# A graph network in fp32 on one core: the second experts put beside the attention's gathers, both expert stages on one loop body, and at most two indirect transfers in flight

## The chip, the cores and the metric

The kernel runs on one core of one Trainium2 chip. The metric is the device time in microseconds (us) of one execution; the median of three runs is given. A profile is one execution taken by the hardware profiler. The engines are PE (matmuls, with PEld for its weight loads), DVE (vector), ACT (activation), POOL (GpSimd, which here issues every indirect DMA) and SP (which here issues the plain DMAs). PSUM is the memory PE writes to, SBUF the memory all engines share.

## What is computed

3,125 nodes of 256 features pass four layers, each added to its input:

```python
x = x + _L0_gnn_ref(_layernorm(x), edge_index, edge_attr_128, ...)       # softmax over 53,125 edges
x = x + _L0_ffn_ref(_layernorm(x)[None], ...)[0]                         # 8 experts, sum of the top 2
x = x + _L1_gnn_ref(_layernorm(x), edge_index, edge_weight, ...)         # weighted sum over edges, batch norm
x = x + _L1_ffn_ref(_layernorm(x)[None], ..., L1_ffn_edge_index)[0]      # 4 experts, gated by graph attention
```

An expert is `gelu(x @ W1[e] + b1[e]) @ W2[e] + b2[e]` with 256 inputs, 512 hidden units and 256 outputs, and each node adds its gate times that. In the first expert layer the gate is a mask of the two best scores of a matmul. In the second one it is a softmax over the two best of four scores, and the scores come from an attention over 32,768 edges and the nodes' own loops: every edge gathers a row of its source node (16 features and 8 attention terms), a softmax over each node's incoming edges weighs them, and a layer norm of the sums gives the scores. The experts' outputs before the gate don't depend on that attention.

## The kernel before, in words

Nodes lie in 25 tiles of 128 (`NT`), taken in `OUT` = 5 groups of `U` = 5. The program is a chain of stages; inside a stage each engine has its own instruction stream, and semaphores order them. At the end of a stage all engines meet. Three stages matter here.

**The f0 stage.** `emit_experts` runs the 8 experts of the first expert layer densely, over all nodes. PE's loop goes over pairs of experts and its body holds 10 steps (2 experts by 5 groups). A step is 16 *up* matmuls of 320 columns (L767, two halves of a group's 640 nodes in two PSUM banks) and 20 *down* matmuls of 256 columns (L752); the downs of a step are issued after the ups of the next one, so that ACT's Gelu (L783) has a step's time. An fp32 matmul shows as two instructions in the profile, so a step has 32 ups and 40 downs. DVE adds each down result, times its gate, to `x` (L800); before that it adds the output biases `b2` times the gate for all experts and tiles (L792). SP loads two experts' weights ahead into two sets of buffers, and each expert's first bias with them. Beside all this POOL puts sorted edge records into DRAM: 112 scatters `sb` (records of the attention's edges) and 416 scatters `sc` (records of the next layer's edges). In `Scatter.run` POOL copies a record column to one of eight slots (L949), waits for its copy, and issues the indirect DMA (L953); a slot is used again when the scatter eight earlier has landed. When all have landed SP reads the sorted records back, and the stage ends.

**The gate stage.** `emit_routing` issues 281 gathers on POOL (L1339), each of 128 rows of 24 floats, up to 16 in flight, into `land` (128 partitions by 281 slots by 24 floats). When all are there, DVE does the softmax by scans along the slots, copying the weighed terms into `state`, which has the slots innermost, and writing the result back to `land` (L1379 to L1431). SP writes `land` to DRAM, 25 gathers pick the nodes' sums (L1346), and DVE makes the gate `gate1`.

**The f1 stage.** `emit_experts` runs the 4 experts of the second expert layer with that gate, and then `x` is stored to `out`.

A third set of scatters, `sa`, lies in an earlier stage (the edge scores): there ACT fills the eight slots (L922) once the scatter that used the slot before has landed, and POOL issues (L938). That stage is not touched.

## Time and profile before

| | us |
|---|---|
| median of 3 runs (4731.6 to 4739.14) | 4732.95 |
| the profiled execution's own time | 4733.81 |
| its span, first to last instruction | 4732.0 |
| busy: PE / DVE / ACT / POOL | 2613.5 / 1511.1 / 717.9 / 2053.9 |

No engine is busy for much over half of the span (PE 55%, POOL 43%, DVE 32%, ACT 15%), so a total says little: each stage has an engine of its own that sets its end. Busy times are therefore read stage by stage, and a wait is read at the instruction that ends the stage. A group's mean duration can exceed its busy time by its count, since instructions of an engine overlap a little.

### The profile page before, as it was taken

What the parts mean: (1) busy time and instruction counts of PE and PEld (TensorE: products, weight loads), DVE (VectorE), ACT (ScalarE), POOL (GpSimd) and SP (SyncE); (2) the same over time, 40 slices, a digit from 0 to 9 for tenths busy, and PEclk for the clock granted to TensorE, in tenths of its full rate; (3) what the DMA queues carried; (4) which work ended last, traced back from release to release, by engine and by line L of the source; (5) the groups of instructions that cost most, each with busy time, mean ns of one, the idle gap of its engine ahead of it and who ended that gap; (6) DMA issues with size and microseconds to landing.
All of it is one profiled execution on the core that took longest, in us unless ns stands there. A gap on an engine that the chain in (4) does not pass through costs nothing. (4 is left out here: it accounts for less than half of the span.)

```text
span 4732.0 us, 46888 instructions
## 1 busy us (share of the span) xinstructions
PE 2613.5 (55%) x10550; PEld 1812.0 (38%) x10551; DVE 1511.1 (32%) x3656; ACT 717.9 (15%) x2517; POOL 2053.9 (43%) x2454
## 2 busy tenths in 40 slices
PE   3194269566665515599999100677667520002898
PEld 3053169233333304477777100433333320001676
DVE  5941012665665485511111000322222310035211
ACT  1063100232222202011111000111111110000111
POOL 0004620465665502755565655266666147741000
PEclk8555555566566556799999555666666655556999
DMA  2021033222222300010000000233333101001000
GB/s 71 10 71 58 22 128 153 65 78 76 78 80 74 80 0 27 1 18 10 10 20 1 1 1 8 65 87 89 90 89 86 27 8 10 9 5 54 9 9 27
DMA packets 125166, 213.75 MB, mean 45 GB/s; under 512 B 56225, under 2 KB 83190, under 8 KB 122806
## 3 DMA queue, kind: packets, MB, share of 16 engines
q0 software_dynamic: 75808, 125.28, 10.8%
q1 hardware_dynamic: 49302, 87.79, 5.5%
q8 instruction: 27, 0.44, 0.0%
q14 instruction: 29, 0.24, 0.0%
HBM read 197.42 MB, written 15.52 MB: 45 GB/s over the span
## 5 line engine op out<-in xcount | busy, mean ns | idle before, releaser
L496 POOL DMA_INDIRECT a0rows<-table,a0idx x462 | 476.4, 1031 | 517.1 <-ACT a0idx L481 404.4
L496 POOL DMA_INDIRECT a1rows<-table,a1idx x444 | 421.9, 950 | 326.0 <-ACT a1idx L481 187.0
L953 POOL DMA_INDIRECT erecords<-sc_slot x416 | 408.4, 982 | 330.2 <-POOL sc_slot L949 313.0
L526 PE MATMUL a1ps<-a1rows,a1w 128*128 128x256 f32 x888 | 433.3, 612 | 187.8 <-DMA a1rows<-table,a1idx 122.9
L526 PE MATMUL a0ps<-a0rows,a0w 128*128 128x257 f32 x924 | 424.4, 596 | 167.9 <-ACT a0w L696 80.6
L752 PE MATMUL f0dn<-f0w,f0hid 128*128 128x256 f32 x1600 | 353.3, 380 | 60.4 <-DVE k_x L800 60.4
L1339 POOL DMA_INDIRECT gt_land<-table_gat,gt_source x281 | 279.7, 995 | 225.4 <-DVEq L1368 140.0
L526 PEld LDWEIGHTS a1ps<-a1rows,a1w 128*128 128x128 f32 x888 | 213.7, 282 | 407.4 <-issue 293.9
L526 PEld LDWEIGHTS a0ps<-a0rows,a0w 128*128 128x128 f32 x924 | 229.0, 282 | 359.6 <-issue 173.9
L938 POOL DMA_INDIRECT records<-sa_slot x176 | 171.3, 973 | 445.1 <-ACT sa_slot L922 390.3
L767 PE MATMUL f0up<-k_xnT,f0w 128*128 128x320 f32 x1280 | 353.6, 435 | 12.9 <-DMA f0b<-in_f_b 12.9
L752 PEld LDWEIGHTS f0dn<-f0w,f0hid 128*128 128x128 f32 x1600 | 305.0, 191 | 106.3 <-DVE k_x L800 60.8
L767 PEld LDWEIGHTS f0up<-k_xnT,f0w 128*128 128x128 f32 x1280 | 245.1, 192 | 111.8 <-issue 15.1
L800 DVE SCALAR_TENSOR_TENSOR k_x<-f0dn,k_gate,k_x 128x256 f32<-128x256 f32 x200 | 96.5, 484 | 573.0 <-PE f0dn L752 540.4
L1503 PE MATMUL gt_psT<-k_ident,gt_tail 128*4 128x128 f32 (+1 forms) x3 | 1.1, 378 | 431.0 <-DVEq L1354 431.0
L565 DVE TENSOR_SCALAR a1w<-k_iota,k_elane,k_eweight 128x128 f32<-128x128 f32 x444 | 144.5, 366 | 288.1 <-PE a1ps L526 180.8
L767 PE MATMUL f1up<-k_xnT,f1w 128*128 128x320 f32 x640 | 178.0, 437 | 79.1 <-DMA f1b<-in_f_b 79.1
L783 ACT ACTIVATE f0hid<-f0up,f0b 128x640 f32<-128x640 f32 x160 | 127.2, 795 | 616.8 <-PE f0up L767 611.4
L382 PE MATMUL es_ps<-k_we_attn,es_ea 128*128 128x1 f32 x832 | 179.5, 345 | 63.0 <-issue 49.3
L125 PE MATMUL l2tp<-k_ident,l2xn 128*128 128x128 f32 x50 | 12.0, 426 | 366.3 <-DVE l2xn L91 366.3
L382 PEld LDWEIGHTS es_ps<-k_we_attn,es_ea 128*128 128x128 f32 x832 | 181.7, 330 | 61.6 <-issue 47.5
L953 POOL DMA_INDIRECT records<-sb_slot x112 | 159.7, 1426 | 85.0 <-POOL sb_slot L949 81.9
(382 smaller groups left out, 3612.7 us busy)
## 6 DMA issues: line engine op xcount, KB each, us to landing
es_ea<-in_eaT SPq DMA_DIRECT2D x16, 1664.0 KB
es_lane<-lane_row SPq DMA_DIRECT2D x16, 832.0 KB
so_rowl<-glane_row SPq DMA_DIRECT2D x32, 256.0 KB
f0w<-in_f_W SPq DMA_DIRECT2D x16, 512.0 KB
a0rows<-table,a0idx POOLq DMA_INDIRECT x462
a1rows<-table,a1idx POOLq DMA_INDIRECT x444
erecords<-sc_slot POOLq DMA_INDIRECT x416
table<-k_tbl SPq DMA_DIRECT2D x10, 650.0 KB, 3.4
```

Source lines behind the costliest of these rows:

```text
L125: ins = nc.tensor.transpose(tp[:, i % SLOTS, k * P:(k + 1) * P], xn[:, i, k * P:(k + 1) * P], S.ident[:])
L382: nc.tensor.matmul(ps[i][:, 2, c:c + 1], ea[:, i, c * P:(c + 1) * P], S.we_attn[:, 0:1], start=True, stop=True)
L496: pool.indirect_dma_start(rows[:, i, 0:TW], None, table, bass.IndirectOffsetOnAxis(ap=idx[:, i:i + 1], axis=0)).then_inc(gathered[i], 16)
L526: nc.tensor.matmul(sum_of(t), w[:, i, :], rows[:, i, 0:width], start=False, stop=False).then_inc(agg_done, 1)
L565: nc.vector.tensor_scalar(w[:, i, :], S.iota[:, 0:P], S.elane[:, bass.ds(c + i, 1)], S.eweight[:, bass.ds(c + i, 1)], ALU.is_equal, ALU.mu ...
L752: ins = nc.tensor.matmul(down[r % 4][:, 0:D], hid[s % 2][:, k, :, :].rearrange("p a n -> p (a n)")[:, j * P:(j + 1) * P], w2[s // OUT][:, ...
L767: ins = nc.tensor.matmul(up[q % 2][:, a, 0:HALF], w1[e][:, k, m * P:(m + 1) * P], S.xnT[:, k, col:col + HALF], start=(k == 0), stop=(k == ...
L783: nc.scalar.activation(hid[s % 2][:, m, :, :], up[m % 2][:, :, 0:HALF], ACT.Gelu, bias=bias1[s // OUT][:, m:m + 1]).then_inc(hid_ready, 1)
L800: nc.vector.scalar_tensor_tensor(S.x[:, t * D:(t + 1) * D], down[r % 4][:, 0:D], gate[:, t, bass.ds(o * 2 + s // OUT, 1)], S.x[:, t * D:(t ...
L938: pool.indirect_dma_start(self.rec_dram, bass.IndirectOffsetOnAxis(ap=self.slot[:, i, 0:1], axis=0), self.slot[:, i, 1:self.rec.shape[2]], ...
L953: pool.indirect_dma_start(self.rec_dram, bass.IndirectOffsetOnAxis(ap=slot[:, i, 0:1], axis=0), slot[:, i, 1:R + 1], None).then_inc(self.p ...
L1339: pool.indirect_dma_start(land[:, j, :], None, S.table_gat, bass.IndirectOffsetOnAxis(ap=source[:, j:j + 1], axis=0)).then_inc(gathered[la ...
```

## The change

`emit_experts` gets a PE loop over experts and, inside it, one over the 5 groups, with a body of one group: 8 up products (a group's 640 nodes in parts of 384 and 256 columns), then its 20 downs. The weights in use stand in one fixed pair of buffers; the next expert's are loaded beside them and copied over, `w1` by DVE and `w2` by ACT. All experts' first biases come in one DMA. The `b2` adds are made group by group ahead of the group's own adds.

`DirectScatter` takes the place of `Scatter` in the f0 stage: it is written out in full, takes offsets and records straight from the record array, without slots or copies, and before a scatter waits until the one two earlier has landed (`FLIGHT`). The 281 gathers get the same wait.

`emit_routing` and the second `emit_experts` become `emit_gate_and_experts`. The 4 experts run there at the start, without their gate: DVE adds `b2` to each down result and keeps it in `y` (the last expert's in `xnT`). POOL's gathers are issued in the same stage. After the gate is made DVE adds gate times `y` to `x`, group by group, and each group is stored as soon as it is done. The arrays of the edge layers are freed before this stage, temporaries share an arena with the weights, and `state` is gone: the scans run in place in `land`, where neighbours along the slots lie 96 bytes apart.

```diff
+    PER = 2 * KH
+    HALVES = ((0, 3), (3, U))
...
+        w1, next1 = sb("w1", [P, KD, H0], F32), sb("w1n", [P, KD, H0], F32)
+        w2, next2 = sb("w2", [P, KH, D], F32), sb("w2n", [P, KH, D], F32)
+        bias1, bias_now = sb("b1", [P, n_experts, KH], F32), sb("b1now", [P, KH], F32)
+        hid = [sb(f"hid{i}", [P, KH, (b - a) * P], F32) for i, (a, b) in enumerate(HALVES)]
         b2_rows = sb("b2", [P, n_experts, D], F32)
...
+        up = [ctx.enter_context(nc.psum_tensor(f"{tag}up{i}", [P, 512], F32)) for i in range(2)]
+        down = [ctx.enter_context(nc.psum_tensor(f"{tag}dn{i}", [P, 512], F32)) for i in range(U)]
...
+        def add_tiles(v, e, g):
+            x_of = lambda j: S.x[:, bass.ds(g * (U * D) + j * D, D)]
+            gate_of = lambda j: gate[:, bass.ds(g * U + j, 1), bass.ds(e, 1)].rearrange("p a b -> p (a b)")
+            for j in range(U):
+                nc.vector.scalar_tensor_tensor(x_of(j), b2_rows[:, bass.ds(e, 1), :].rearrange("p a d -> p (a d)"), gate_of(j),
+                                               x_of(j), ALU.mult, ALU.add)
+            v.drain()
+            for j in range(U):
+                v.wait_ge(down_done, U + (e * OUT + g) * U + j + 1)
+                nc.vector.scalar_tensor_tensor(x_of(j), down[j][:, 0:D], gate_of(j), x_of(j), ALU.mult, ALU.add).then_inc(added, 1)
...
+            load(0)
+            load2(0)
+            with nc.allow_non_contiguous_dma(reason="biases, one element to a partition"):
+                sp.dma_start(bias1[:], b1.rearrange("e (k p) -> p e k", p=P)).then_inc(small, 16)
+            sp.dma_start(b2_rows[:], b2.unsqueeze(0).to_broadcast([P, n_experts, D])).then_inc(small, 16)
+            with sp.Fori(1, n_experts) as e:
+                sp.wait_ge(live1, e)
+                load(e)
+                sp.wait_ge(live2, e)
+                load2(e)
...
+            pe.sem_inc(down_done, U)
+            with nc.Fori(0, n_experts, engines=[pe.engine], head_slot={pe.engine: 0}) as e:
+                with pe.Fori(0, OUT) as g:
+                    turn = e * OUT + g
+                    pe.wait_ge(live1, e + 1)
+                    for half, (a, b) in enumerate(HALVES):
+                        size = (b - a) * P
+                        for m in range(KH):
+                            q = half * KH + m
+                            pe.wait_ge(hid_ready, turn * PER + q + 1)
+                            for k in range(KD):
+                                ins = nc.tensor.matmul(up[q % 2][:, 0:size], w1[:, k, m * P:(m + 1) * P],
+                                                       S.xnT[:, k, bass.ds(g * (U * P) + a * P, size)],
+                                                       start=(k == 0), stop=(k == KD - 1))
+                            ins.then_inc(up_done, 1)
+                    pe.wait_ge(live2, e + 1)
+                    for half, (a, b) in enumerate(HALVES):
+                        pe.wait_ge(hid_ready, turn * PER + (half + 1) * KH + 2)
+                        for j in range(a, b):
+                            pe.wait_ge(added, turn * U + j + 1)
+                            for k in range(KH):
+                                ins = nc.tensor.matmul(down[j][:, 0:D], hid[half][:, k, (j - a) * P:(j - a + 1) * P],
+                                                       w2[:, k, :], start=(k == 0), stop=(k == KH - 1))
+                            ins.then_inc(down_done, 1)
 
...
+            act.sem_inc(hid_ready, 2)
+            act.wait_ge(small, 32)
+            with act.Fori(0, n_experts) as e:
+                act.wait_ge(down_done, U + e * NT)
+                act.wait_ge(arrived2, e * 16 + 16)
+                nc.scalar.copy(w2[:], next2[:]).then_inc(live2, 1)
+                nc.scalar.copy(bias_now[:].unsqueeze(1), bias1[:, bass.ds(e, 1), :])
+                act.drain()
+                with act.Fori(0, OUT) as g:
+                    turn = e * OUT + g
+                    for half, (a, b) in enumerate(HALVES):
+                        act.wait_ge(down_done, turn * U + b)
+                        for m in range(KH):
+                            q = half * KH + m
+                            act.wait_ge(up_done, turn * PER + q + 1)
+                            nc.scalar.activation(hid[half][:, m, :], up[q % 2][:, 0:(b - a) * P], ACT.Gelu,
+                                                 bias=bias_now[:, m:m + 1]).then_inc(hid_ready, 1)
 
...
+            def weights_over(e):
+                v.wait_ge(up_done, e * (OUT * PER))
+                v.wait_ge(arrived1, e * 16 + 16)
+                nc.vector.tensor_copy(w1[:], next1[:]).then_inc(live1, 1)
+
+            v.sem_inc(added, U)
+            v.wait_ge(arrived1, 16)
+            nc.vector.tensor_copy(w1[:], next1[:]).then_inc(live1, 1)
+            v.wait_ge(small, 32)
+            with v.Fori(0, n_experts - 1) as e:
+                with v.Fori(0, OUT - 1) as g:
+                    add_tiles(v, e, g)
+                weights_over(e + 1)
+                with v.Fori(OUT - 1, OUT) as g:
+                    add_tiles(v, e, g)
+            with v.Fori(n_experts - 1, n_experts) as e:
+                with v.Fori(0, OUT) as g:
+                    add_tiles(v, e, g)
...
-                nc.gpsimd.tensor_copy(slot[:, i:i + 1, :], self.rec[:, bass.ds(count, 1), :]).then_inc(self.copied, 1)
-                count = pool.snap(o * 8 + i + 1)
-                pool.wait_ge(self.copied, 1)
-                pool.wait_ge(self.copied, count)
-                pool.indirect_dma_start(self.rec_dram, bass.IndirectOffsetOnAxis(ap=slot[:, i, 0:1], axis=0),
-                                        slot[:, i, 1:R + 1], None).then_inc(self.put[i], 16)
...
+        R = self.rec.shape[2]
+        for c in range(self.first, self.last):
+            turn, lane = divmod(c - self.first, 8)
+            if c - self.first >= FLIGHT:
+                earlier, its_lane = divmod(c - self.first - FLIGHT, 8)
+                pool.wait_ge(self.put[its_lane], 16 * (earlier + 1))
+            pool.indirect_dma_start(self.rec_dram, bass.IndirectOffsetOnAxis(ap=self.rec[:, c + 1, 0:1], axis=0),
+                                    self.rec[:, c + 1, 1:R], None).then_inc(self.put[lane], 16)
+
...
+        y = sb("y", [P, (NE1 - 1) * NT * D], F32)
...
             pool.wait_ge(unpacked, 1)
             for j in range(J):
                 turn, lane = divmod(j, GRING)
-                if turn:
-                    pool.wait_ge(gathered[lane], 16 * turn)
+                if j >= FLIGHT:
+                    earlier, its_lane = divmod(j - FLIGHT, GRING)
+                    pool.wait_ge(gathered[its_lane], 16 * (earlier + 1))
                 pool.indirect_dma_start(land[:, j, :], None, S.table_gat,
                                         bass.IndirectOffsetOnAxis(ap=source[:, j:j + 1], axis=0)).then_inc(gathered[lane], 16)
...
+            def take_tiles(e, g):
+                for j in range(U):
+                    v.wait_ge(down_done, U + (e * OUT + g) * U + j + 1)
+                    nc.vector.tensor_tensor(y[:, bass.ds(e * (NT * D) + g * (U * D) + j * D, D)], down[j][:, 0:D],
+                                            b2_rows[:, bass.ds(e, 1), :].rearrange("p a d -> p (a d)"), ALU.add).then_inc(taken, 1)
+
...
+            for g in range(OUT):
+                for j in range(U):
+                    v.wait_ge(down_done, U + ((NE1 - 1) * OUT + g) * U + j + 1)
+                    nc.vector.tensor_tensor(last_y(g * U + j), halves(down[j][:, 0:D]), halves(b2_rows[:, NE1 - 1, :]),
+                                            ALU.add).then_inc(taken, 1)
+            v.drain()
+            nc.vector.tensor_copy(start, flag[:])
...
                 h = f // HC if f < HW else f - HW
-                nc.vector.tensor_tensor_scan(state[:, f, :], decay[:, h, :], state[:, f, :], 0.0, ALU.mult, ALU.add)
+                nc.vector.tensor_tensor_scan(land[:, :, f], decay[:, h, :], land[:, :, f], 0.0, ALU.mult, ALU.add)
...
+            for g in range(OUT):
+                for e in range(NE1):
+                    for t in range(g * U, (g + 1) * U):
+                        x_of = halves(S.x[:, t * D:(t + 1) * D])
+                        y_of = last_y(t) if e == NE1 - 1 else halves(y[:, (e * NT + t) * D:(e * NT + t + 1) * D])
+                        nc.vector.scalar_tensor_tensor(x_of, y_of, S.gate1[:, t, e:e + 1], x_of, ALU.mult, ALU.add)
+                    v.drain()
+                v.sem_inc(tiled, 1)
...
+            for g in range(OUT):
+                sp.wait_ge(tiled, g + 1)
+                last = min((g + 1) * U, NT - 1)
+                sp.dma_start(out[g * U * P:last * P, :].rearrange("(t p) d -> p t d", p=P), x3[:, g * U:last, :]).then_inc(done, 16)
+            sp.dma_start(out[rows:N, :], x3[0:N - rows, NT - 1, :]).then_inc(done, 16)
+            sp.wait_ge(done, 16 * (OUT + 1))
...
-            beside = (Scatter(nc, S, "sb", recg, rec_dram, EARLY, GREC, S.rec_sb, stage),
-                      Scatter(nc, S, "sc", rece, erec_dram, 0, NC, S.erec_sb, stage))
+            beside = (DirectScatter(nc, S, "sb", recg, rec_dram, EARLY, GREC, S.rec_sb),
+                      DirectScatter(nc, S, "sc", rece, erec_dram, 0, NC, S.erec_sb))
...
-                emit_routing(nc, S, A)
-            emit_experts(nc, S, "f1", A, NE1, S.gate1)
...
+            emit_gate_and_experts(nc, S, A, out)
```

## Rows read from the trace of the kernel before

**Rows 1.** Busy time by stage: f0 experts, tail, aggregation, gathers, gate, f1 experts.

```profile
core 0: us, PE busy (x) PEld busy (x) DVE busy (x) ACT busy (x) POOL busy (x), PEclk, DMA share, GB/s
1855.00:2618.00 763.00, 695.24 (x2880) 550.08 (x2880) 176.60 (x401) 128.46 (x161) 474.66 (x720) 0.95 0.06 13
2618.00:2957.00 339.00, 0.00 (x0) 0.00 (x0) 0.00 (x0) 0.00 (x0) 197.85 (x337) 0.51 0.02 3
2957.00:3836.00 879.00, 580.82 (x1388) 328.11 (x1388) 247.32 (x708) 118.90 (x535) 421.92 (x444) 0.62 0.27 72
3836.00:4203.00 367.00, 0.00 (x0) 0.00 (x0) 1.73 (x5) 0.42 (x1) 279.69 (x281) 0.50 0.10 10
4203.00:4341.00 138.00, 2.59 (x9) 0.82 (x9) 79.38 (x127) 5.18 (x6) 23.64 (x25) 0.50 0.08 27
4341.00:4732.00 391.00, 349.90 (x1440) 276.27 (x1440) 88.13 (x201) 64.80 (x81) 0.00 (x0) 0.95 0.07 21
```

**Rows 2.** The scatters of the f0 stage by line: ns least/median/most, first and last start.

```profile
L953 POOL DMA_INDIRECT erecords<-sc_slot x416: 979/982/991, 2127.3 to 2947.2; - x139
L953 POOL DMA_INDIRECT records<-sb_slot x112: 963/966/7170, 1856.7 to 2125.3; - x112
```

**Rows 3.** Groups by line: POOL's copy of a record ahead of each scatter.

```profile
L949 POOL COPY sc_slot<-k_rece 128x4 int32 (+1 forms) x416 | 81.2, 195 | 2.0
```

**Rows 4.** Timeline, end of the f0 stage: start, duration, [idle before <-releaser].

```profile
2947.16 0.98 POOL L953 DMA_INDIRECT erecords<-sc_slot  x1 [0.76 <-POOL sc_slot L949]
...
2957.24 0.14 DVE L1627 MEMSET k_tbl<- 128x100 f32 x1 [339.39 <-PEq L1525]
```

**Rows 5.** Timeline, f0 stage: one run of bias adds on DVE, two scatters in it.

```profile
1875.60 9.99 DVE L792 SCALAR_TENSOR_TENSOR k_x<-f0b,k_gate,k_x 128x256 f32<-128x256 f32 x25 [0.50 <-issue]
...
1876.89 1.22 POOL L953 DMA_INDIRECT records<-sb_slot  x1 [0.76 <-POOL sb_slot L949]
...
1879.26 7.16 POOL L953 DMA_INDIRECT records<-sb_slot  x1 [0.76 <-POOL sb_slot L949]
```

**Rows 6.** Timeline, edge-score stage: scatters of a ring of eight, ACT's refills.

```profile
394.61 1.31 POOL L938 DMA_INDIRECT records<-sa_slot  x1 [368.48 <-ACT sa_slot L922]
...
401.34 0.19 ACT L922 COPY sa_slot<-k_recg 128x2 int32 x1 [6.90 <-DMA records<-sa_slot]
...
540.28 0.96 POOL L938 DMA_INDIRECT records<-sa_slot  x1 [0.30 <-ACT sa_slot L922]
541.54 0.96 POOL L938 DMA_INDIRECT records<-sa_slot  x1 [0.31 <-issue]
...
542.53 0.19 ACT L922 COPY sa_slot<-k_recg 128x2 int32 x1 [1.09 <-DMA records<-sa_slot]
```

**Rows 7.** Timeline of PE: first down matmuls of f0, two steps' downs of f1.

```profile
1949.42 3.78 PE L752 MATMUL f0dn<-f0w,f0hid 128*128 128x256 f32 x8 [60.40 <-DVE k_x L800]
...
4526.23 17.43 PE L752 MATMUL f1dn<-f1w,f1hid 128*128 128x256 f32 x80
```

**Rows 8.** The gathers by line and in the timeline, from DVE's drain to DVE's first reader.

```profile
L1368 DVEq DRAIN  x1: 494/494/494, 3835.2 to 3835.2; - x1
...
3836.00 0.95 POOL L1339 DMA_INDIRECT gt_land<-table_gat,gt_source  x1 [139.99 <-DVEq L1368]
...
L1339 POOL DMA_INDIRECT gt_land<-table_gat,gt_source x281: 941/947/1401, 3836.0 to 4200.0; - x141
...
4203.23 2.95 DVE L1379 TENSOR_TENSOR gt_best<-gt_land,gt_start 128x1124 f32<-128x1124 f32 x1 [365.33 <-DMA gt_land<-table_gat,gt_source]
```

**Rows 9.** Groups by line: DVE in the gate stage, the operations moved onto `land`.

```profile
L1431 DVE SCALAR_TENSOR_TENSOR gt_land<-gt_best,gt_init,gt_state 128x281 f32<-128x281 f32 x20 | 14.2, 927 | 0.1
L1420 DVE TENSOR_TENSOR_SCAN gt_state<-gt_decay,gt_state 128x281 f32<-128x281 f32 x20 | 12.8, 718 | 0.1
L1413 DVE TENSOR_TENSOR gt_state<-gt_land,gt_mass 128x4496 f32<-128x4496 f32 x1 | 11.3, 11347 | 0.0
```

**Rows 10.** Timeline, last add of the kernel; DMA issues by line, KB and us to landing.

```profile
4716.27 0.48 DVE L800 SCALAR_TENSOR_TENSOR k_x<-f1dn,k_gate,k_x 128x256 f32<-128x256 f32 x1 [1.24 <-PE f1dn L752]
...
f1b<-in_f_b SPq DMA_DIRECT2D x4, 2.0 KB, 4.9
```

More of the change, by code:

```diff
@@ L965, in finish, with __init__, run @@
             sp.wait_ge(self.put[i], 16 * (self.last - self.first))
+        if self.rec_sb is not None:
+            rows = self.rec_dram[0:P * self.rec_sb.shape[1], :]
+            sp.dma_start(self.rec_sb[:], rows.rearrange("(p c) r -> p c r", p=P)).then_inc(self.back, 16)
+            sp.wait_ge(self.back, 16)
+class DirectScatter:
+    def __init__(self, nc, S, tag, rec, rec_dram, first, last, rec_sb=None):
+        self.nc, self.rec, self.rec_dram, self.rec_sb = nc, rec, rec_dram, rec_sb
+        self.first, self.last = first, last
+        self.back = S.sem(tag + "_back")
+        self.put = [S.sem(f"{tag}_put{i}") for i in range(8)]
+    def run(self, pool):
+        R = self.rec.shape[2]
[6 more added lines that the diff above has]
+                                    self.rec[:, c + 1, 1:R], None).then_inc(self.put[lane], 16)
+    def finish(self, sp):
+        for i in range(8):
+            sp.wait_ge(self.put[i], 16 * ((self.last - self.first) // 8))
         if self.rec_sb is not None:
@@ L1298, in emit_routing @@
     var_in, rooted, dz, de = (sem("gt_" + n) for n in ("var", "root", "dz", "de"))
+    arrived1, arrived2, small, live1, live2 = (sem("f1_" + n) for n in ("w1", "w2", "small", "live1", "live2"))
+    up_done, hid_ready, down_done, taken, tiled, done = (sem("f1_" + n) for n in ("up", "hid", "down", "taken", "tiled", "out"))
     J, H = GJ, HEADS
+    PER = 2 * KH
+    HALVES = ((0, 3), (3, U))
+    W1, b1, W2, b2 = A["f1_W1"], A["f1_b1"], A["f1_W2"], A["f1_b2"]
     with ExitStack() as ctx:
@@ L1430, in _ @@
                 h = f // HC if f < HW else f - HW
-                nc.vector.scalar_tensor_tensor(land[:, :, f], best[:, h, :], init[:, f:f + 1], state[:, f, :], ALU.mult, ALU.add)
+                nc.vector.scalar_tensor_tensor(land[:, :, f], best[:, h, :], init[:, f:f + 1], land[:, :, f], ALU.mult, ALU.add)
             v.drain().then_inc(kept, 1)
@@ L1500, in _ @@
         def _(pe):
+            pe.sem_inc(down_done, U)
+            with nc.Fori(0, NE1, engines=[pe.engine], head_slot={pe.engine: 0}) as e:
+                with pe.Fori(0, OUT) as g:
+                    turn = e * OUT + g
+                    pe.wait_ge(live1, e + 1)
+                    for half, (a, b) in enumerate(HALVES):
+                        size = (b - a) * P
+                        for m in range(KH):
+                            q = half * KH + m
+                            pe.wait_ge(hid_ready, turn * PER + q + 1)
+                            for k in range(KD):
+                                ins = nc.tensor.matmul(up[q % 2][:, 0:size], w1[:, k, m * P:(m + 1) * P],
+                                                       S.xnT[:, k, bass.ds(g * (U * P) + a * P, size)],
+                                                       start=(k == 0), stop=(k == KD - 1))
+                            ins.then_inc(up_done, 1)
+                    pe.wait_ge(live2, e + 1)
+                    for half, (a, b) in enumerate(HALVES):
+                        pe.wait_ge(hid_ready, turn * PER + (half + 1) * KH + 2)
+                        for j in range(a, b):
+                            pe.wait_ge(taken, turn * U + j + 1)
+                            for k in range(KH):
+                                ins = nc.tensor.matmul(down[j][:, 0:D], hid[half][:, k, (j - a) * P:(j - a + 1) * P],
+                                                       w2[:, k, :], start=(k == 0), stop=(k == KH - 1))
+                            ins.then_inc(down_done, 1)
             for round_, n in enumerate((H, H, GW)):
```

272 lines of the change are left out of this document (126 added, 146 removed).

## The prediction

> **What bounds the kernel now.** I read the busy times by stage first. In the f0 stage PE is busy for 695 of 763 us and DVE and PE are done at 2618; then come 339 us in which nothing but POOL works [rows 1]. The scatters by line say why: the last of 416 starts at 2947.2 [rows 2], and DVE's next work is at 2957.24, 10.1 us later [rows 4]. So f0 is set by POOL's 528 scatters, not by its matmuls. A scatter takes POOL 0.97 to 0.98 us, but they start 1.97 us apart: (2947.2 - 2127.3) / 415 [rows 2]; the rest is the 0.195 us copy [rows 3] and 0.76 us from the copy to the transfer [rows 4].
>
> In the gather stage nothing but POOL works for 367 us; then DVE makes the gate for 138 us; then PE runs the f1 experts for 350 of 391 us while POOL does nothing [rows 1]. These three follow each other, though only the last adds need the gate.
>
> The reader is to see three stretches with one engine at work each: 339, 367 and 391 us. The profiled execution took 4733.8 us against a median of 4733.0, so sums made on it need no correction. A difference under 0.2% (9 us) could not be told from no change.
>
> **f0, the scatters.** Copy and wait for the copy go. What is left is POOL's own pitch. In the edge-score stage POOL issues without a copy of its own, 541.54 - 540.28 = 1.26 us apart, 0.96 at work and 0.30 between [rows 6]. 112 x 1.265 + 416 x (0.98 + 0.30) = 675 us.
>
> The new wait can hide under that pitch or not. Queued behind it on POOL are only later scatters; SP's read-back and the stage's end wait for those. In the edge-score stage ACT's copy k+8 waits for scatter k: the one issued at 540.28 lets ACT start at 542.53, 2.25 us later [rows 6]. A scatter two pitches on is due after 2.53 us, plus nothing if POOL restarts 0.28 us or less after the landing. The first gather starts at 3836.00, 0.31 us after the drain it waited for ended (3835.2 + 0.494) [rows 8]; the loop over slots needs 0.76 us after its copy [rows 4], but with register arithmetic between, which the written-out code has not. I take 0.3: the wait costs next to nothing. At 0.76 the pitch is (2.25 + 0.76) / 2 = 1.50.
>
> DVE can hold POOL up. While DVE runs 25 adds with both tensors in SBUF (L792, 9.99 us), the first scatter takes 1.22 us and the second 7.16, to beyond the run's end [rows 5]. Over the eight runs `sb` lost (2125.3 - 1856.7) - 111 x 1.92 = 55 us [rows 2]. The same 200 adds now come as 40 runs of 5, 2.1 us each. If a run only stretches its first scatter by 0.25, that is 10 us; if each blocks in full, 83. I take 40, between. Adds from PSUM (L800) are not in that account: beside them `sc` stays within 979 to 991 ns [rows 2].
>
> The Trainium skill (SBUF — State Buffer, "Who interferes with whom") has a vector instruction with two SBUF inputs hold the shared port for that one instruction. By it a scatter would wait out one add of 0.48 us at most, 19 us in all, and the total would be 21 us lower; the 7.16 us row, many adds long, speaks against that.
>
> Transfers of SP delay landings too: the first scatter, issued behind a large load, let ACT go on only after 6.73 us [rows 6], 4.2 us beyond the free 2.53. f0 has 16 weight loads, a fifth the size each: 16 x 2 = 30 us, between 0 and 16 x 4.2 = 67. Eight copies of `w1` on DVE, about 1 us each, add 6.
>
> Sum: 675 + 40 + 30 + 6 = 751. From 1856 the last scatter starts near 2606 instead of 2947: **-341 us**, unless PE ends later.
>
> **f0, PE.** A step's matmul columns are the same: 5,120 up and 5,120 down, 17.25 us (two steps' downs take 17.27 [rows 7], ups as long); 40 of them are 690. The 60.4 us in which PE waited for the 200 bias adds [rows 7] go, as 5 adds of 2 us lie under a step. Added: ACT's first Gelu waits for all biases in one DMA, 4,096 single elements where 512 landed in 4.9 us [rows 10], say 12 us later than now (0 to 25); at each new expert ACT copies `w2` before its Gelu while PE has two up products (2.6 us) to run: 0.3 us x 8. The old order put a step of matmuls between up and down; now Gelu of the second part runs under the first three downs (5.2 us), so I charge nothing; without that cover 1 us a step. A loop edge charges nothing either: the 80 downs across the old edge run 17.43 us without a gap [rows 7]; one without cover would be late by 1 us a step, too. PE ends at 2618 - 60 + 14 = 2572, 34 us ahead of POOL. That bounds the gain at 372.
>
> **The gathers.** POOL's pitch was (4200.0 - 3836.0) / 280 = 1.30 us. The last one's data let DVE start 4203.23 - 4199.98 = 3.25 us after its issue [rows 8], 16 semaphores being passed in between, so the landing is some 2.75. With 0.31 to restart the pitch is 3.06 / 2 = 1.53: 281 x 1.53 = 430, against 364: +66. Both ends: no change (0), and (3.25 + 0.31) / 2 = 1.78 (+136). Eight weight loads at 2 us and DVE's copies add 19: **+85**. Late next: DVE's first read of `land`, at 4288.
>
> **The f1 experts.** 20 steps are 345 us, from 3836 with some 20 us of loading and biases to about 4205, hidden under gathers that end at 4288; without that cover each us of PE counts in full. DVE takes 100 down results in that time, one per 3.5 us, and the adds from PSUM did not disturb POOL above.
>
> **After the gathers.** The gate chain of 138 us [rows 1] stays. Of it 20 scans move from contiguous `state` (0.64 us each) to `land`. L1431 already writes `land` at 0.71 us each, and L1413 reads it at 2.5 ns an element [rows 9]. If a strided read and a strided write overlap, this costs 4 us; if they add, the scans, L1413 and L1431 together cost 36. I take **+8**. Then 100 adds in runs of 5: 0.48 + 4 x 0.40 and 0.40 for the drain, 2.48 x 20 = 50 us. The last store is 565 KB instead of 3,125 KB; the tail after the last add was 4732.0 - 4716.75 = 15.2 us [rows 10]; I take 6 (3 to 15). The old stretch from 4341.4 to the end was 390.6: 56 - 391 = **-335**.
>
> **Sum.** -341 + 85 + 8 - 335 = -583: 4733.8 - 583 = 4151, or **4150 us**.
>
> **Rivals.**
> (a) Gathers land in time, at the floor of 1.25 to 1.30: -66, 4085 us. For it: scatters do (2.25 us). Against: 3.25 us, less seven semaphores passed. The Trainium skill (DMA: Bandwidth & Descriptors, "Anatomy of one DMA — SWDGE (gpsimd) path") gives about 2.0 us fixed, most of it the write receipt, slowest from HBM; by it gathers into SBUF would land before scatters, and the total would be this rival's. The two rows here stand the other way round.
> (b) The wait on two in flight takes the place of the copy's wait: POOL restarts 0.76 us after a landing. Scatters at 1.50 (528 x 0.22 = +116), gathers at (3.25 + 0.76) / 2 = 2.0 (+132): about 4400 us.
> (c) Slower, by the same place: the bound of two decides alone if landing and restart together reach about 4.1 us for all 809 transfers, a pitch p with 528 x (p - 1.28) + 281 x (p - 1.53) = 583, p = 2.08. At the 6.73 us row's latency, p = 3.4: 5200 us. For it: that row [rows 6]. Against: it stands beside far larger loads than these stages have, and later in the same stage it is 2.25.
> (d) PE at half clock. Expert stages were granted 0.95, the aggregation 0.62 at two thirds busy [rows 1]. If shorter loops opened gaps, f0's 690 would be 1380, and the time some 5000 us. Nothing in the steps opens such gaps.
>
> **Chances.** Forecast 70%, (a) 12%, (b) 12%, (c) 3%, (d) 2%, none visible 1%. Faster 0.94, same 0.01, slower 0.05. The range: low end PE-bound f0 (-31), gathers at the floor (-66) and no strided cost (-8), 4040; high end DVE blocking in full (+43), loads (+37), strides (+28), gathers at 1.78 (+70) would be 4330 if all came; I stop at 4310.
>
> **What would show it.** Right: scatter starts 1.27 to 1.30 us apart and the last near 2606; f0 PE without the 60 us wait; gathers 1.5 apart, f1 matmuls inside them; 100 adds in 50 us at the end. Wrong: idle time before scatters or gathers over 0.5 us with a DMA as releaser; scatters of 2 us at each run of adds; PE gaps between a step's ups and downs; scans above 1 us.

## The result and the profile after

The changed kernel takes 4954.2 us (median of 8 runs, 4939.0 to 4961.0) against 4732.3 us before (8 runs, 4726.6 to 4746.0): a ratio of 1.0462, 95% interval 1.0446 to 1.0479. It is **4.6% slower**, where a gain of 12% was forecast. The profiled execution took 4965.4 us, its span 4963.5.

Busy times by stage of the changed kernel, columns as in [rows 1]: f0 while GpSimd scatters, the rest of f0, tail and aggregation, the gathers, the rest of f1, the gate, the last adds. PEclk is the granted share of TensorE's full clock.

```profile
core 0: us, PE busy (x) PEld busy (x) DVE busy (x) ACT busy (x) POOL busy (x), PEclk, DMA share, GB/s
1874.00:2633.00 759.00, 219.28 (x646) 145.44 (x646) 39.10 (x87) 41.38 (x77) 521.51 (x528) 0.60 0.04 7
2633.00:3199.00 566.00, 544.32 (x2235) 421.83 (x2234) 145.28 (x323) 137.70 (x260) 0.00 (x0) 0.97 0.04 11
3199.00:4076.00 877.00, 575.51 (x1388) 325.20 (x1388) 246.17 (x706) 118.52 (x535) 421.92 (x444) 0.63 0.27 72
4076.00:4459.00 383.00, 92.52 (x224) 55.28 (x224) 6.87 (x17) 14.64 (x27) 265.62 (x281) 0.55 0.12 16
4459.00:4763.00 304.00, 284.93 (x1172) 221.60 (x1173) 36.50 (x84) 74.15 (x140) 0.00 (x0) 0.96 0.02 7
4763.00:4913.00 150.00, 12.30 (x54) 9.04 (x53) 89.05 (x137) 7.42 (x9) 23.62 (x25) 0.55 0.07 25
4913.00:4963.50 50.50, 0.00 (x0) 0.00 (x0) 41.57 (x101) 0.00 (x0) 0.00 (x0) 0.50 0.19 64
```

The scatters are as quick as forecast, but beside them TensorE gets through 646 of its 2,880 matmuls in 759 us, where it had run all of them in 763 [rows 1]. When the last scatter is out, it does the other 2,235 in 566 us, at a granted clock of 0.97. The gathers of f1 show the same: 224 matmuls in 383 us beside them, 1,172 in 304 us behind them.

Scatters and gathers of the changed kernel by line (ns least/median/most, first and last start), for [rows 2] and [rows 8]:

```profile
L990 POOL DMA_INDIRECT erecords<-k_rece x416: 954/962/1910, 2068.4 to 2631.3; - x139
L990 POOL DMA_INDIRECT records<-k_recg x112: 953/962/1238, 1874.6 to 2067.1; - x112
...
L1419 POOL DMA_INDIRECT gt_land<-table_gat,gt_source x281: 939/946/955, 4076.5 to 4457.5; - x141
```

TensorE's groups by line, with busy time and mean ns of one, then the idle time before them and its releasers; f0's two, then f1's:

```profile
L773 PE MATMUL f0up<-k_xnT,f0w 128*128 x1280 | 402.9, 470 | 464.5 <-issue 445.3 <-DVE f0w L817 12.2 <-ACT f0hid L805 7.0
L783 PE MATMUL f0dn<-f0w,f0hid 128*128 128x256 f32 x1600 | 373.3, 391 | 101.6 <-issue 92.6 <-ACT f0hid L805 9.0
...
L1646 PE MATMUL f1up<-k_xnT,gt_arena 128*128 x640 | 205.0, 475 | 259.3 <-issue 174.2 <-ACT gt_arena L1622 70.1 <-DVE gt_arena L1463 15.0
L1656 PE MATMUL f1dn<-gt_arena 128*128 128x256 f32 x800 | 188.3, 392 | 58.8 <-issue 47.7 <-ACT gt_arena L1622 11.1
```

In f0 nearly all of the idle time is "issue" (538 of 566 us), in f1 222 of 318: the profile names no releaser for it, which does not say that there was none. The timeline has the shape of it, where [rows 7] has 80 matmuls in a row:

```profile
2254.76 0.80 PE L773 MATMUL f0up<-k_xnT,f0w 128*128 x1 [2.00 <-issue]
2258.26 0.80 PE L773 MATMUL f0up<-k_xnT,f0w 128*128 x1 [2.70 <-issue]
2335.91 2.93 PE L773 MATMUL f0up<-k_xnT,f0w 128*128 x4 [76.85 <-issue]
2347.11 2.92 PE L773 MATMUL f0up<-k_xnT,f0w 128*128 x4 [8.27 <-issue]
2357.70 2.07 PE L773 MATMUL f0up<-k_xnT,f0w 128*128 x4 [7.66 <-issue]
```

Matmuls of one product, with no wait of the program between them, come one by one 2 us late; then nothing for 77 us; then a product each 11 us. What the other engines did meanwhile, a weight load of TensorE first:

```profile
2253.36 0.29 PEld L773 LDWEIGHTS f0up<-k_xnT,f0w 128*128 128x128 f32 x1 [2.52 <-issue]
2256.18 0.48 DVE L730 SCALAR_TENSOR_TENSOR k_x<-f0dn,k_gate,k_x 128x256 f32 x1 [21.22 <-DMA records<-sa_slot]
2278.58 0.48 DVE L730 SCALAR_TENSOR_TENSOR k_x<-f0dn,k_gate,k_x 128x256 f32 x1 [21.91 <-DMA records<-sa_slot]
2335.28 0.58 ACT L805 ACTIVATE f0hid<-f0up,f0b1now 128x384 f32<-128x384 f32 x1 [123.43 <-DMA records<-sa_slot]
```

The load at 2253.36 stands 1.40 us before the matmul at 2254.76, and that one 1.40 us before the next load: TensorE mostly starts one instruction each 1.40 us, with no wait in the program between them. The 77 us are another matter. By the program the product at 2335.91 needs the PSUM bank that a Gelu frees, and ScalarE starts this Gelu only at 2335.28, although its input was done near 2247 and the downs that it waits for near 2198. The products 11 us apart follow a Gelu each, too. (The DMA that the two other engines' lines name as releaser belongs to an earlier stage and had long landed.) VectorE takes 22.4 us from one add to the next, of down results that were all done by 2237. So all three engines are late by themselves, and in this stretch TensorE also waits for ScalarE: one step of 72 matmuls takes 201.6 us, from the product at 2134.32 to the same one at 2335.91. In f1 the longest gaps are 76.2 and 69.2 us, beside gathers; the second one the profile itself puts down to ScalarE (L1622).

The ends of f0 (for [rows 4]) and of the kernel (for [rows 10]), and DVE's first read of `land` (for [rows 8]):

```profile
3198.69 0.14 DVE L1787 MEMSET k_tbl<- 128x100 f32 x1 [1.45 <-PEq L1683]
...
4775.56 2.96 DVE L1487 TENSOR_TENSOR gt_arena<-gt_land,gt_arena 128x1124 f32<-128x1124 f32 x1
...
4913.30 6.36 DVE L1600 SCALAR_TENSOR_TENSOR k_x<-gt_y,k_gate,k_x 128x256 f32<-128x256 f32 x15
...
4954.17 2.07 DVE L1600 SCALAR_TENSOR_TENSOR k_x<-k_xnT,k_gate,k_x 128x256 f32<-128x256 f32 x5
```

f0's end moved from 2957.2 to 3198.7; what follows took 1764.8 us in place of 1774.8. So the loss is made in f0, and f1's own gaps eat the gain of the overlap.

### The profile page after: what moved, and what is told of

It is laid out like the page before. It is cut to its first block and busy times, and to the rows that moved or that the text cites. A ratio compares the mean times of both kernels' runs of the same rounds, so it can differ in the third digit from the quotient of the medians.

```text
span 4963.5 us, 46764 instructions
## 1 busy us (share of the span) xinstructions
PE 2708.7 (55%) x10550; PEld 1834.4 (37%) x10551; DVE 1524.0 (31%) x3668; ACT 794.8 (16%) x2781; POOL 1882.9 (38%) x1926
## 5 line engine op out<-in xcount | busy, mean ns | idle before, releaser
L773 PE MATMUL f0up<-k_xnT,f0w 128*128 x1280 | 402.9, 470 | 464.5 <-issue 445.3
L990 POOL DMA_INDIRECT erecords<-k_rece x416 | 413.2, 993 | 150.9 <-issue 140.6
L783 PE MATMUL f0dn<-f0w,f0hid 128*128 128x256 f32 x1600 | 373.3, 391 | 101.6 <-issue 92.6
L730 DVE SCALAR_TENSOR_TENSOR k_x<-f0dn,k_gate,k_x 128x256 f32 (+1 forms) x200 | 96.4, 484 | 1045.6 <-DMA records<-sa_slot 664.8
L1419 POOL DMA_INDIRECT gt_land<-table_gat,gt_source x281 | 265.6, 945 | 257.0 <-DVEq L1448 140.7
L1646 PE MATMUL f1up<-k_xnT,gt_arena 128*128 x640 | 205.0, 475 | 259.3 <-issue 174.2
L805 ACT ACTIVATE f0hid<-f0up,f0b1now 128x384 f32<-128x384 f32 (+1 forms) x320 | 168.7, 528 | 1066.9 <-DMA records<-sa_slot 603.1
L1646 PEld LDWEIGHTS f1up<-k_xnT,gt_arena 128*128 128x128 f32 x640 | 127.5, 206 | 337.0 <-issue 215.0
L1656 PE MATMUL f1dn<-gt_arena 128*128 128x256 f32 x800 | 188.3, 392 | 58.8 <-issue 47.7
L990 POOL DMA_INDIRECT records<-k_recg x112 | 108.3, 967 | 293.1 <-POOLq L851 207.9
```

What stands on the lines that cost most here:

```text
L773: ins = nc.tensor.matmul(up[q % 2][:, 0:size], w1[:, k, m * P:(m + 1) * P], S.xnT[:, k, bass.ds(g * (U * P) + a * P, size)], start=(k == 0 ...
L783: ins = nc.tensor.matmul(down[j][:, 0:D], hid[half][:, k, (j - a) * P:(j - a + 1) * P], w2[:, k, :], start=(k == 0), stop=(k == KH - 1))
L805: nc.scalar.activation(hid[half][:, m, :], up[q % 2][:, 0:(b - a) * P], ACT.Gelu, bias=bias_now[:, m:m + 1]).then_inc(hid_ready, 1)
L990: pool.indirect_dma_start(self.rec_dram, bass.IndirectOffsetOnAxis(ap=self.rec[:, c + 1, 0:1], axis=0), self.rec[:, c + 1, 1:R], None).the ...
L1419: pool.indirect_dma_start(land[:, j, :], None, S.table_gat, bass.IndirectOffsetOnAxis(ap=source[:, j:j + 1], axis=0)).then_inc(gathered[la ...
L1646: ins = nc.tensor.matmul(up[q % 2][:, 0:size], w1[:, k, m * P:(m + 1) * P], S.xnT[:, k, bass.ds(g * (U * P) + a * P, size)], start=(k == 0 ...
```

## The experiments

Each ratio is to the kernel before as run beside it, whose median lay between 4707 and 4746 us; times of different experiments can therefore differ by up to 0.8% for no other reason.

**Which part of the change?** Four theories: W, the wait for two in flight; L, the new short loops of TensorE, ScalarE and VectorE; S, a stream of GpSimd written out without a loop; R, a transfer every 1.27 us.

**Eight in flight.**

```diff
-FLIGHT = 2
+FLIGHT = 8
```

> The changed kernel with eight scatters or gathers in flight in place of two, the rest unchanged. The stage of the first experts (f0) loses 553 us of TensorE time in gaps while GpSimd scatters, and the second experts (f1) about 300 us beside the gathers. Theory W (GpSimd standing at its wait for two in flight holds up the other engines): the gaps go, f0 ends near 2650 in place of 3197, the whole takes 4100 to 4400 us. Theories L (the new short loops of TensorE, ScalarE and VectorE are slow beside GpSimd's transfers), S (the written-out stream of GpSimd is what harms) and R (it is the rate of a transfer every 1.27 us): no change, 4920 to 4990 us.

4966.6 us, ratio 1.055 (1.051 to 1.059). W falls.

**The old scatters in f0**, the rest of the change kept (arguments cut at the dots; `Scatter.run` is put back as it was).

```diff
-            beside = (DirectScatter(nc, S, "sb", ...), DirectScatter(nc, S, "sc", ...))
+            beside = (Scatter(nc, S, "sb", ...), Scatter(nc, S, "sc", ...))
```

> The changed kernel with the old scatters of f0 (a loop on GpSimd, each record copied to a slot, eight in flight, one each 1.97 us), the new expert loops and the rest of the change kept. W, S and R: the gaps of TensorE in f0 go, f0 ends with GpSimd near 2970 in place of 3197, 4720 us in all. L: the gaps stay as long as GpSimd scatters, f0 ends at 3200 to 3400, 4950 to 5150 us.

4670.3 us, ratio 0.992 (0.990 to 0.995). TensorE's idle time ahead of f0's up products is 16 us, with the new loops: L falls.

**The new scatters alone** in the kernel before, with the same lines turned round.

> The kernel before with nothing but the new scatters in f0 (written out, no slots, two in flight), its own expert loops kept. W, S and R: the old loops open the same gaps, TensorE ends f0 at 3000 to 3200, 4780 to 4980 us. L: TensorE ends f0 near 2580 as before, GpSimd near 2620, f0 is some 310 us shorter, 4400 to 4440 us.

4955.1 us, ratio 1.052 (1.048 to 1.056): the whole loss, from the scatters alone. The groups of the old loops in this kernel:

```profile
L768 PE MATMUL f0up<-k_xnT,f0w 128*128 128x320 f32 x1280 | 384.3, 455 | 344.8 <-issue 256.4 <-ACT f0hid L784 74.9 <-DMA f0b<-in_f_b 13.4
L753 PE MATMUL f0dn<-f0w,f0hid 128*128 128x256 f32 x1600 | 380.3, 394 | 260.1 <-issue 171.5 <-DVE k_x L801 88.6
```

**Lots of eight from a loop.** GpSimd copies eight records at once and issues their eight scatters; two lots of slots take turns. The heart of the new class:

```diff
+                if not is_first:
+                    pool.wait_ge(self.put[lot], 128 * (o - self.first))
+                at = pool.snap(o * 16 + (lot * 8 + 1), min_val=1, max_val=self.last * 16 - 7)
+                nc.gpsimd.tensor_copy(slot[:, lot * 8:lot * 8 + 8, :], self.rec[:, bass.ds(at, 8), :])
+                pool.drain()
+                for i in range(lot * 8, lot * 8 + 8):
+                    pool.indirect_dma_start(self.rec_dram, bass.IndirectOffsetOnAxis(ap=slot[:, i, 0:1], axis=0),
+                                            slot[:, i, 1:R], None).then_inc(self.put[lot], 16)
```

> The changed kernel with f0's scatters in a loop on GpSimd that copies eight records at once and then issues their eight scatters, up to sixteen in flight: a rate of one each 1.3 to 1.4 us, no wait for two in flight, no written-out stream. W and S: the gaps of f0 go, f0 ends near 2650, about 4400 us. L and R: the gaps stay, f0 ends near 3200, 4930 to 4990 us.

4428.8 us, ratio 0.941 (0.937 to 0.945). R at its word falls, for seven of eight scatters still follow each other at 1.26 to 1.29 us; but each lot costs a pause of 1.9 us more, and that was not kept apart from the loop. So S got a rival, B: the unbroken train.

**The same lots written out**, `pool.Fori` replaced by Python's `range`.

> The run that scattered in lots of eight from a loop took 4429 us and had no long gaps in f0. Here the same lots, the same copies, waits and scatters are written out one behind the other, with no loop on GpSimd. Theory S (a stream written out, with no loop, is what holds up the other engines): TensorE's gaps come back, f0 ends near 3200, 4930 to 4990 us. Theory B (a long unbroken train of scatters every 1.27 us does it, and the pause of some 2 us that each lot makes lets the others through): no gaps, 4400 to 4450 us.

4448.0 us, ratio 0.939 (0.936 to 0.942). S falls. The Trainium skill (Runtime: NRT & Kernel Launch, "Instruction fetch mechanics") has a taken branch out of the fetched window wait for a fetch. That could have made gaps of this kind, but the instruction queues moved 6 packets in f0 of the changed kernel and 8 in f0 of this one, which has no long gaps, and 39 in f0 of the run with eight memsets below, which has few: the runs speak against it.

**Larger lots**, 28 and 52 in place of 8, still from a loop.

> The loop of lots in f0 with lots of 28 and 52 scatters in place of eight: a pause only every 36 to 66 us. S: still a loop, so no gaps, about 4400 us. B: the trains are long again, the gaps come back for most of f0, 4700 to 4960 us.

4964.8 us, ratio 1.048 (1.045 to 1.052): a loop, and all of the loss. B holds.

**Only a pause.** The changed kernel's own scatters of f0, but after each eight a wait for these eight.

```diff
-            if c - self.first >= FLIGHT:
-                earlier, its_lane = divmod(c - self.first - FLIGHT, 8)
-                pool.wait_ge(self.put[its_lane], 16 * (earlier + 1))
+            if turn and lane == 0:
+                for i in range(8):
+                    pool.wait_ge(self.put[i], 16 * turn)
```

> The changed kernel's written-out scatters of f0, straight from the records and without copies, but GpSimd waits after each eight until all eight have landed, in place of two in flight. S: the gaps stay, 4930 to 5000 us. B: each eight ends in a pause of 2 to 5 us, the gaps go, f0 ends with GpSimd 800 to 1000 us after it began, 4520 to 4720 us.

4458.5 us, ratio 0.941 (0.939 to 0.944). A wait for eight landings, once in eight, in place of the wait before each scatter makes the changed kernel 10% faster. In GpSimd's timeline the pause is 1.9 us of idle time once in eight, against 0.30:

```profile
2230.47 0.96 POOL L990 DMA_INDIRECT erecords<-k_rece  x1 [0.30 <-issue]
2233.34 0.96 POOL L990 DMA_INDIRECT erecords<-k_rece  x1 [1.92 <-DMA erecords<-k_rece]
2234.61 0.96 POOL L990 DMA_INDIRECT erecords<-k_rece  x1 [0.30 <-issue]
```

**Pause or mean rate?** Theory D: only a pause lets the others through, so a train longer than they have work in hand for stalls them. M, later K: they run on what the transfers leave over, all of it from about 1.5 us a transfer up; K adds a store of some ten transfers ahead of the stall.

**Lots of 14 and 16.**

> Loops of lots in f0 with lots of 14 and 16 scatters: a pause of some 2 us every 20 us, so that the mean over train and pause is about 1.39 us a scatter, the same as in the run with lots of 28 and 52 (4965 us), while the longest train is a third as long. Theory D (the others stall when a train is longer than they have work in hand for): few gaps, 4400 to 4450 us. Theory M (what decides is the mean rate, from about 1.45 us a scatter down something fills up): the gaps come back, 4700 to 4970 us.

4884.4 us, ratio 1.032 (1.030 to 1.035). Against D, for M.

**Lots of 28 and 52 with long pauses**, by memsets on GpSimd in each lot.

```diff
                 pool.drain()
+                for _ in range(size // 4):
+                    nc.gpsimd.memset(self.idle[:], 0)
+                    pool.drain()
```

> Loops of lots in f0 with lots of 28 and 52 scatters, and in each lot memsets on GpSimd of some 7 and 12 us on top of its pause: the trains are as long as in the run that took 4965 us, the mean rate is one scatter each 1.6 to 1.7 us. M: no gaps, f0 ends with GpSimd some 860 us after it began, 4480 to 4540 us. D: TensorE stalls in every train and catches up in the pauses alone, f0 takes some 1240 us, 4800 to 4900 us.

4868.6 us, ratio 1.029 (1.026 to 1.032). As D had it, and a miss for M; the mean came out at 1.54 us a scatter. One train of 52 and its pause in stretches of 8 us, columns as above (the third to fifth and the seventh stretch left out):

```profile
2438.90:2446.90 8.00, 8.00 (x38) 6.74 (x37) 0.97 (x2) 2.48 (x5) 6.13 (x7) 1.00 0.02 1
2446.90:2454.90 8.00, 7.24 (x30) 5.28 (x28) 0.48 (x1) 0.00 (x0) 6.17 (x7) 1.00 0.02 1
...
2478.90:2486.90 8.00, 0.76 (x1) 0.50 (x2) 0.00 (x0) 0.58 (x1) 6.17 (x7) 0.50 0.03 1
...
2494.90:2502.90 8.00, 2.93 (x4) 1.18 (x4) 0.00 (x0) 0.58 (x1) 5.94 (x7) 0.50 0.02 1
2502.90:2510.90 8.00, 2.07 (x4) 1.18 (x4) 0.00 (x0) 0.58 (x1) 3.19 (x5) 0.50 0.01 1
2510.90:2518.90 8.00, 6.12 (x17) 5.00 (x18) 0.00 (x0) 2.37 (x5) 6.40 (x12) 0.58 0.00 0
```

TensorE runs freely for some 15 us of this train (10 to 15 us in three other trains), then almost stops, and comes back in the last stretch, where GpSimd is as busy as ever, with 12 memsets. So it is the transfers that hold the others up, not a busy GpSimd, and the stall sets in only some ten transfers into a train.

**One memset and a drain behind each scatter.**

> The changed kernel with one memset of one column on GpSimd behind each scatter of f0, otherwise as it is: no pauses at all, but every scatter a little later, about 1.4 to 1.6 us apart in place of 1.27. Theory K (a store of about ten transfers fills, and empties at one each 1.4 to 1.5 us; when it is full the other engines stall): no gaps from 1.5 us up, 4420 to 4500 us; at 1.4 us or less some gaps. Theory D (only a pause of over 1.5 us lets the others through): the gaps stay, 4900 us and more.

5286.5 us, ratio 1.114 (1.109 to 1.119). It could not tell: the drain behind a scatter made it one each 2.9 us, so f0 waited for GpSimd until about 3520, with TensorE done by 2600. A memset of 160 columns instead of one, for which K had 4480 to 4620 us and D 5000 and more, gave the same (5296.2 us).

**One memset without a drain**, each on a column of its own.

```diff
+            for i in range(1):
+                at = (c - self.first) * 1 + i
+                self.nc.gpsimd.memset(self.idle[:, at:at + 1], 0)
```

> The changed kernel with one memset of one column on GpSimd behind each scatter of f0 and no drain (the drain behind each made it one scatter each 2.9 us, which is a pause each time): the scatters evenly some 1.4 to 1.6 us apart, no pauses. Theory K (a store of about ten transfers fills and empties at one each 1.4 to 1.5 us): at 1.5 us no gaps, 4420 to 4480 us; at 1.4 us gaps after some tens of scatters, 4700 to 4950 us. Theory D (only a pause lets the others through): the gaps stay, 4950 to 5050 us.

4884.9 us, ratio 1.037 (1.033 to 1.041), inside K's range for 1.4 us; but the scatters did not come as meant. Their mean distance is 1.41 us, yet more than half start 1.27 us after the one before, as without the memset, and others up to 3.2 us. So this is no test of an even 1.4 us, and no hit for K.

**Three memsets.**

> The same with three memsets of one column behind each scatter: evenly some 1.6 to 1.9 us apart, no pauses. K: no gaps, f0 as long as its 528 scatters take, 4480 to 4620 us. D: the gaps stay, 5000 us and more.

4731.8 us, ratio 1.005 (1.002 to 1.008). Both missed: the memsets nearly fitted into GpSimd's 0.3 us. Half of the scatters start 1.31 us apart or less, and the mean came to 1.45 us, not 1.6 or more.

**Eight memsets.**

> The changed kernel with eight memsets of one column behind each scatter of f0, in place of the three whose cost lay within GpSimd's own 0.3 us between two scatters: evenly 1.5 to 1.8 us apart, no pauses, no lots. K (the other engines run on what GpSimd's transfers leave over, all of it from about 1.5 us a scatter up): TensorE idle for under a tenth of the train, f0 ends with GpSimd, 4430 to 4580 us. D (only pauses let the others through): as with three memsets or worse, 4730 us and more.

4506.3 us, ratio 0.951 (0.948 to 0.954). Most scatters are 1.46 to 1.47 us apart, without any pause that the program makes, and TensorE is busy for 0.89 of the time: D falls. Put side by side, by the busy times of the stretch 2100 to 2590 (490 us over the number of scatters; TensorE busy over 490; for eight in flight the stretch ends at 2540, as its scatters do):

| kernel | us a scatter | TensorE busy |
|---|---|---|
| the new scatters, old loops | 1.32 | 0.21 |
| the change | 1.33 | 0.17 |
| lots of 28 and 52 | 1.37 | 0.20 |
| eight in flight | 1.40 | 0.18 |
| lots of 14 and 16 | 1.40 | 0.32 |
| one memset each | 1.41 | 0.32 |
| three memsets each | 1.45 | 0.56 |
| pause after eight | 1.49 | 0.91 |
| lots of eight, either way | 1.52 | 0.96 |
| eight memsets each | 1.54 | 0.89 |
| lots of 28 and 52, long pauses | 1.55 | 0.44 |
| before | 1.98 | 1.00 |

Between 1.33 and 1.5 us TensorE goes from nearly stalled to nearly free. (Busy time flatters the stalled rows, as a matmul at the lower clock is busy for longer: by number it is 172 matmuls for the change, 1,929 for lots of eight from a loop and 2,043 before.) The mean is not the whole account. The row with long pauses is far out of order, with trains far longer than the store. Rows of about 1.40 range from 0.18 to 0.32. And the mean is in part an outcome: in the runs with eight in flight and with one or three memsets it is longer than what the program set. Where the program set the mean, by pauses or even spacing and with short trains, the limit lies between lots of 14 and 16 (15 distances of 1.26 and one of 3.5 us: 1.40) and the pause after eight (seven of 1.26 and one of 2.87: 1.46).

**Both stages mended, by loops of lots.** f1's gathers go from a loop into landing slots, and GpSimd copies each lot on to `land`.

> The loop of lots in f0 and in f1 a like loop of gathers: eight rows' indices copied at once, eight gathers into landing slots, the rows copied on to their place when the lot has landed. S and B: the 300 us of gaps in f1 go too, the experts of f1 end about 350 us after the stage begins and the gathers some 450 us after it, so that f1 loses 200 to 280 us against the run with lots in f0 alone: 4130 to 4230 us. If neither holds in f1 (theory L there): 4400 to 4450 us.

4180.7 us, ratio 0.881 (0.879 to 0.884).

**Both stages mended, by the pause alone.** The edit of the pause, made in f0 and f1.

> The changed kernel with one edit made twice: the written-out scatters of f0 and the written-out gathers of f1 wait after each eight for all eight to land, in place of two in flight; no loops, no slots. Theory B as found (pauses let the others through): f0 as in the run with the pause in f0 alone (4459 us), and f1 without the 300 us of gaps, its gathers some 460 us long: 4170 to 4250 us. If the gaps of f1 have another cause: 4440 to 4480 us.

4158.8 us, ratio 0.880 (0.878 to 0.882). f0, the gathers, and gate with adds:

```profile
1846.00:2667.00 821.00, 727.82 (x2880) 550.02 (x2880) 182.19 (x408) 176.57 (x337) 511.40 (x528) 0.96 0.06 14
3547.00:3967.00 420.00, 358.48 (x1440) 274.45 (x1440) 45.57 (x109) 89.10 (x170) 265.45 (x281) 0.94 0.12 20
3967.00:4157.00 190.00, 2.58 (x9) 0.81 (x9) 126.62 (x227) 5.19 (x6) 23.58 (x25) 0.50 0.11 37
```

All 1,440 matmuls of f1 now lie inside the gathers, as the change meant.

**A third place.** The trace of before holds the stall too, in the stage of [rows 6], from which the pitch of 1.265 us was read. Its busy times while GpSimd scatters there, and right behind:

```profile
395.00:650.00 255.00, 56.91 (x404) 52.54 (x404) 9.36 (x13) 32.22 (x168) 170.94 (x176) 0.50 0.12 41
650.00:760.00 110.00, 110.00 (x1061) 109.82 (x1061) 24.22 (x33) 0.00 (x0) 0.00 (x0) 0.50 0.52 197
```

There ScalarE refills the slots; it was made to refill them only when all eight scatters have landed:

```diff
-                if not is_first:
-                    act.wait_ge(self.put[i], 16 * (o - self.first))
+                if not is_first and i == 0:
+                    for k in range(8):
+                        act.wait_ge(self.put[k], 16 * (o - self.first))
```

> The run with the pause after each eight scatters of f0 and each eight gathers of f1 (4159 us), with the same pause in a third place that the change does not touch: in the edge-score stage ScalarE refills the eight slots only when all eight scatters have landed. In the trace of before TensorE is busy for 57 of 255 us beside these scatters, one each 1.27 us, and for 110 of 110 us right behind them. Theory K (the other engines run on what GpSimd's transfers leave over): the scatters take some 270 us in place of 250, TensorE's 230 us of work there run beside them, the stage ends about 150 us earlier: 3970 to 4060 us. If TensorE is slow there for another reason: 4150 to 4190 us.

> The kernel before with nothing but that pause in the edge-score stage. K: some 150 us less, 4540 to 4620 us. If TensorE is slow there for another reason: 4730 to 4760 us.

4049.6 us, ratio 0.856 (0.854 to 0.857), with all three pauses, and 4606.5 us, ratio 0.973 (0.971 to 0.974), with this one alone in the kernel before. Both as K has them. The same stretch with all three:

```profile
395.00:650.00 255.00, 214.84 (x2080) 212.82 (x2080) 49.19 (x68) 18.29 (x152) 152.07 (x151) 0.50 0.43 160
```

All 2,080 matmuls of the stage, where 404 had got through. The kernel with three pauses takes 14.4% less time than before, and 18% less than the change (4049.6 against 4954.2).

## Why the prediction was wrong

**The step that failed** is that of f0's PE, "PE ends at 2618 - 60 + 14 = 2572, 34 us ahead of POOL", and with it "hidden under gathers" for the f1 experts. Both put the cost of GpSimd's closer transfers to the other engines at nothing. TensorE ended f0 at 3196.7, 607 us later than forecast counted from the stage's first scatter. Its speed beside scatters had been read where these were 1.97 us apart; the change brought them to 1.27, and the price of that stood in the very stage that gave the pitch.

By its terms, against the profiled execution:

- **Scatters: right.** 751 us forecast from first to last start, 756.7 measured. The wait for two cost little: 66 us of idle time behind landings, in 18 places, where 30 were put to loads. The 40 us for VectorE's adds did not come; the longest scatter took 1.91 us.
- **f0 in all: 760 us forecast, 1324 measured** (3198.7 - 1874.6): +564, all of it TensorE's later end.
- **Gathers: mis-sized.** 1.53 us apart forecast, (4457.5 - 4076.5) / 280 = 1.36 measured. That is nearer to rival (a)'s 1.30. With the pause they are 1.50 apart, take 420 us and hide the experts.
- **f1 experts: not hidden.** DVE read `land` 452 us after the first gather by the forecast, 699 by the trace: +247.
- **Strided `land`: +8 forecast, nothing seen.** From first read to first add 137.7 us, against 138.2.
- **The end: 56 forecast, 50.2 measured** (43 of adds, 7 of tail).

Sum: 4151 + 564 + 247 - 8 - 6, and 18 for f0 starting later behind unchanged stages, is 4966; the execution took 4965.4. The stages between f0 and the gathers took 877 us, against 879.

**The rivals.** (b) and (c) had the loss in the wait for two in flight; eight in flight lost as much. (The sum of (c) at p = 3.4 comes to some 5800 us by its own formula, not 5200.) (d) had the place and nearly the time (TensorE with gaps, some 5000 us), but laid the gaps to the shorter loops, and the new scatters open them with the old loops as well. "Nothing in the steps opens such gaps" was the sentence to doubt: the granted clock beside the scatters was 0.60, mostly the lower of its two levels, 1.2 GHz, as (d) said of gaps.

That the kernel with two pauses takes 4159 us, near the forecast 4150, does not make the forecast right: its f0 is bound by TensorE (821 us, not 760), and its gathers are shorter.

## What to carry to other kernels

When an engine is made to issue faster, ask what its neighbours did in the time that it left between; read their speed in a stage of the same trace where it already issues at the new rate, and look for idle time put down to "issue", with the program's own waits at hand, since such a gap can still be a wait for another engine. Where other engines have work beside GpSimd's indirect transfers, try a wait after each eight until the eight have landed: a few lines, worth here 10% in f0 (4459 against 4954 us), 7% more in f1 (4159 against 4459) and 2.7% in a stage that the change leaves alone. In this kernel a mean start distance under 1.5 us between such transfers was the sign; elsewhere it is a reason to look at TensorE's busy share.

## What the runs showed of the hardware

Trains of GpSimd's indirect transfers hold up TensorE, ScalarE and VectorE alike, for writes to HBM and for reads into SBUF, while the DMA engines are busy for 4% (scatters) and 12% (gathers, with the weights) of the time. In the changed kernel TensorE then mostly starts one instruction each 1.40 us, a matmul each 2.80; ScalarE starts a Gelu 88 us after its input was done, and VectorE takes 22.4 us from add to add. The stall sets in some ten transfers into a train and goes in a pause of about 2 us after eight; after 16 such a pause is too short.

The Trainium skill (SBUF — State Buffer, "Who interferes with whom") says "PE and ACT never wait on anyone", and that a DMA never contends with a compute engine. For ports that may hold; for transfers that GpSimd issues in trains these runs differ, with TensorE busy for 0.17 of the time in place of 1.00, and the measurement decides.

Which resource fills is open: it was shown how dense the transfers may be, not where they queue. K's store is a picture of the delay before the stall, no more. What fills is not a queue of transfers that have yet to land: the change has at most two of these, and stalls as with eight in flight. That TensorE's instructions come evenly spaced points at their way to the engine, but this is not shown. It was not tried whether fewer elements to a transfer would move the limit, nor whether the recording of an execution takes a part.
